# DLRM tower on one core: 16-bit indices, one plain chunk, later batches, gram fills in one run

## What was changed

The indices that are compared with row numbers are stored and loaded as 16-bit integers in place of 32-bit ones, in the same layout. The bounds of the first group's pieces move from 0, 2, 4, 6, 8 to 0, 1, 3, 5, 8, so `DIRECT` is 1 in place of 2, and the low part of a piece is made just after the one-hot of its first chunk. In the plan most batches come one to three chunks later. Each fill of 8 parts runs unbroken, where other steps stood between its halves, and those steps are gathered between the fills: around the last batches, layer 1 of tile 1 is split around batch 14, and the bottom part of tile 2 stands ahead of fill 6.

```diff
--- before.py
+++ after.py
@@ -24,6 +24,7 @@
 F32 = mybir.dt.float32
 F32R = mybir.dt.float32r
 I32 = mybir.dt.int32
+I16 = mybir.dt.int16
 ACT = mybir.ActivationFunctionType
 ALU = mybir.AluOpType
 
@@ -56,7 +57,7 @@
 IDS_BASE = [sum(len(ONE_HOT_GROUPS[i]) * OH_COLS[i] for i in range(g)) for g in range(GROUPS + 1)]
 
 
-BOUNDS = [[0, 2, 4, 6, 8]] + [[0, m // 2, m] for m in CHUNKS[1:]]
+BOUNDS = [[0, 1, 3, 5, 8]] + [[0, m // 2, m] for m in CHUNKS[1:]]
 PIECES = [len(bounds) - 1 for bounds in BOUNDS]
 
 
@@ -122,7 +123,7 @@
         raw = sb("raw", [OH_P, 2, MAX_COLS])
         hi = sb("hi", [OH_P, 2, MAX_COLS], F32R)
         lo = sb("lo", [OH_P, 2, MAX_COLS], F32R)
-        ids_bc = sb("ids_bc", [OH_P, IDS_BASE[GROUPS]], I32)
+        ids_bc = sb("ids_bc", [OH_P, IDS_BASE[GROUPS]], I16)
         row_no = {m: sb(f"row_no_{m}", [OH_P, m]) for m in sorted(set(CHUNKS))}
         one_hot = sb("one_hot", [OH_P, OH_RING, 2 * B], F32R)
         bottom_sb = sb("bottom_sb", [P, B])
@@ -549,8 +550,8 @@
                 g = max(i for i in range(GROUPS) if CHUNK_BASE[i] <= n)
                 c = n - CHUNK_BASE[g]
                 make_one_hot(g, c)
-                if g == 0 and c + 1 in BOUNDS[0][1:-1]:
-                    split_lo(0, BOUNDS[0].index(c + 1))
+                if g == 0 and c in BOUNDS[0][1:-1]:
+                    split_lo(0, BOUNDS[0].index(c))
                 if g > 0 and c == 1:
                     split_lo(g, 1)
                 if g + 1 < GROUPS and c == CHUNKS[g] - 1:
@@ -603,16 +604,14 @@
     def bottom(t):
         return [("bottom part", t)]
 
-    return (lookup(0, 0, 6) + batches(0) + lookup(0, 6) + lookup(1, 0, 3) + batches(1) + lookup(1, 3) + batches(2)
-            + lookup(2, 0, 5) + batches(3) + lookup(2, 5) + lookup(3, 0, 2) + batches(4) + lookup(3, 2, 7) + batches(5)
-            + lookup(3, 7) + lookup(4, 0, 4) + batches(6) + lookup(4, 4, 7) + batches(7) + lookup(4, 7)
-            + lookup(5, 0, 3) + fill(0, 0, 4) + lookup(5, 3, 4) + fill(0, 4) + lookup(5, 4, 5) + batches(8)
-            + fill(1, 0, 4) + lookup(5, 5, 6) + fill(1, 4) + lookup(5, 6, 8) + batches(9) + lookup(5, 8)
-            + batches(10) + bottom(0) + fill(2, 0, 4) + bottom(1) + batches(11) + fill(2, 4) + layer_1(0, 0)
-            + fill(3, 0, 4) + layer_1(0, 1) + fill(3, 4) + layer_1(0, 2) + batches(12)
-            + fill(4, 0, 4) + layer_2(0, 0, 1) + fill(4, 4) + layer_2(0, 2, 3) + fill(5, 0, 4) + batches(13)
-            + fill(5, 4) + batches(14) + layer_1(1, 0, 1) + batches(15) + layer_1(1, 2)
-            + fill(6, 0, 4) + layer_2(1, 0) + fill(6, 4) + bottom(2) + fill(7) + layer_2(1, 1)
+    return (lookup(0) + batches(0) + lookup(1, 0, 4) + batches(1) + lookup(1, 4) + lookup(2, 0, 1) + batches(2)
+            + lookup(2, 1, 6) + batches(3) + lookup(2, 6) + lookup(3, 0, 3) + batches(4) + lookup(3, 3) + batches(5)
+            + lookup(4, 0, 4) + batches(6) + lookup(4, 4, 7) + batches(7) + lookup(4, 7)
+            + lookup(5, 0, 4) + fill(0) + lookup(5, 4, 6) + batches(8) + fill(1) + lookup(5, 6, 8) + batches(9)
+            + lookup(5, 8) + batches(10) + bottom(0) + bottom(1) + batches(11) + fill(2) + layer_1(0, 0, 1)
+            + fill(3) + layer_1(0, 2) + batches(12) + layer_2(0, 0, 1) + fill(4) + layer_2(0, 2, 3) + batches(13)
+            + fill(5) + layer_1(1, 0, 1) + batches(14) + layer_1(1, 2) + batches(15)
+            + bottom(2) + fill(6) + layer_2(1, 0) + fill(7) + layer_2(1, 1)
             + fill(8) + layer_2(1, 2, 3)
             + layer_1(2) + bottom(3) + layer_2(2) + [("layer 2 bias",)] + layer_1(3) + layer_2(3))
 
@@ -657,7 +656,10 @@
 
     by_place = ids.reshape(P, TILES, F - 1)
     ids_rows = np.concatenate([by_place[:, t, GATHERED[:N_GATHERED[t]]] for t in range(TILES)], axis=1)
-    ids_cols = [by_tile(ids[:, f:f + 1])[0, start:] for group, start in zip(ONE_HOT_GROUPS, OH_FROM) for f in group]
+
+    low_half = np.ascontiguousarray(ids).view(np.int16).reshape(B, F - 1, 2)[:, :, 0]
+    ids_cols = [by_tile(low_half[:, f:f + 1])[0, start:]
+                for group, start in zip(ONE_HOT_GROUPS, OH_FROM) for f in group]
 
     arrays = {
         "ids_rows": ids_rows,
```

## The computation

```python
e = stack([tbl_f[ids[:, f]] for f in range(26)], axis=1)      # 512 x 26 x 128, 26 tables of fp32 rows
all_emb = concatenate([bottom_output[:, None, :], e], axis=1) # 512 x 27 x 128
gram = einsum('bfd,bgd->bfg', all_emb, all_emb)
z = gram[:, TRIU_I, TRIU_J]                                   # 351 pairs a sample
h = concatenate([z, bottom_output], axis=1)                   # 512 x 479
h = maximum(h @ W_top1 + b_top1, 0)                           # 512
h = maximum(h @ W_top2 + b_top2, 0)                           # 256
y = h @ W_top3                                                # 512 x 1
```

## Where the time went without the edit

| | |
|---|---|
| median of 3 runs (lowest to highest) | 106.93 us (106.78 to 313.02) |
| the profiled execution | 107.1 us, span 105.3 us |
| PE busy | 98.8 us, 94% |
| POOL busy | 63.5 us, 60% |
| DVE busy | 66.4 us, 63% |
| ACT busy | 54.4 us, 52% |
| mean DMA rate | 173 GB/s, 18.20 MB |
| chain that ended last | POOL 56%; PE 19%; issue 17%; DMA 5% |

### Profiler output for the unedited kernel

One profiled execution on the slowest core, in us unless ns is written; L12 is line 12 of the kernel. 1 busy time (PEld: TensorE's weight loads), 2 busy tenths in 40 slices (PEclk: granted clock), 3 DMA queues, 4 the chain that ended last, 5 costly groups with the idle time before them and its releaser, 6 DMA issues.

```text
span 105.3 us, 3340 instructions
## 1 busy us (share of the span) xinstructions
PE 98.8 (94%) x1474; PEld 81.2 (77%) x1474; DVE 66.4 (63%) x103; ACT 54.4 (52%) x68; POOL 63.5 (60%) x67
## 2 busy tenths in 40 slices
PE   4999999996999997999999999989999999999991
PEld 4964788884888885888878889869867898799880
DVE  0069999999799989986998662113625424532321
ACT  3124269967944990995280836532923853502020
POOL 3777787787877787778877777777777200002000
PEclk9999999999999999999999999999999999999999
DMA  2999999995993697214994225242343341140200
GB/s 32 258 365 362 377 311 329 328 360 183 291 397 136 190 325 286 50 33 119 268 352 140 62 56 181 76 119 56 105 145 103 80 142 29 54 142 11 60 0 1
DMA packets 10967, 18.20 MB, mean 173 GB/s; under 512 B 2303, under 2 KB 5169, under 8 KB 10845
## 3 DMA queue, kind: packets, MB, share of 16 engines
q1 hardware_dynamic: 8489, 13.32, 38.3%
q0 software_dynamic: 1904, 3.87, 13.0%
q10 hardware_dynamic: 560, 0.81, 2.6%
HBM read 16.49 MB, written 1.50 MB: 171 GB/s over the span
## 4 chain that ended last, share of the span: by engine, by line
POOL 56%; PE 19%; issue 17%; DMA 5%; DVE 0%; DVEq 0%
POOL rows_sb L297 56%; PE bank L392 8%; PE bank L409 6%; DMA rows_sb<-tbl,ids_sb 3%; PE bank L361 3%; PE bank L384 2%; DMA ids_sb<-ids_rows 2%; PE bank L339 1%; PE bank L401 0%; DVE pre_sb L541 0%; DVEq L111 0%
## 5 line engine op out<-in xcount | busy, mean ns | idle before, releaser
L297 POOL DMA_INDIRECT rows_sb<-tbl,ids_sb x58 | 62.0, 1069 | 18.8 <-issue 17.4
L509 DVE TENSOR_SCALAR one_hot<-ids_bc,row_no 128x1024 fp32r<-128x1024 int32 (+1 forms) x52 | 36.8, 745 | 9.2 <-DMA ids_bc<-ids_cols 5.9
L327 PE MATMUL bank<-one_hot,hi 128*128 128x512 f32 (+1 forms) x100 | 40.0, 400 | 0.1
L327 PE MATMUL bank<-one_hot,lo 128*128 128x512 f32 (+1 forms) x100 | 38.4, 384 | 0.0
L448 ACT ACTIVATE feat<-bank 128x512 f32<-128x512 f32 (+1 forms) x16 | 17.9, 1121 | 9.7 <-PE bank L339 9.7
L327 PEld LDWEIGHTS bank<-one_hot,hi 128*128 128x128 f32 x100 | 18.8, 188 | 4.0 <-DVE one_hot L509 0.4
L327 PEld LDWEIGHTS bank<-one_hot,lo 128*128 128x128 f32 x100 | 18.8, 188 | 3.5 <-issue 0.2
L518 DVE COPY gram_sb<-bank 32x432 f32<-32x432 f32 (+1 forms) x18 | 9.9, 549 | 15.2 <-PE bank L361 15.1
L433 ACT ACTIVATE hi<-raw 128x1024 fp32r<-128x1024 f32 (+2 forms) x13 | 13.1, 1048 | 8.7 <-DMA raw<-tbl 8.7
L361 PEld LDWEIGHTS bank<-feat 128*27 128x27 f32 x1024 | 11.6, 104 | 5.5 <-issue 4.1
L456 ACT ACTIVATE gram_sb<-bank 32x432 f32<-32x432 f32 (+1 forms) x18 | 8.7, 484 | 13.4 <-PE bank L361 13.3
(11 more groups left out here) (24 smaller groups left out, 37.8 us busy)
## 6 DMA issues: line engine op xcount, KB each, us to landing
raw<-tbl SPq DMA_DIRECT2D x12, 256.0 KB, 6.3
raw<-tbl SPq DMA_DIRECT2D x8, 320.0 KB, 5.5
ids_bc<-ids_cols SPq DMA_DIRECT2D x4, 512.0 KB, 5.0
gram_dump<-gram_sb SPq DMA_DIRECT2D x4, 364.5 KB
raw<-tbl SPq DMA_DIRECT2D x8, 128.0 KB, 4.2
rows_sb<-tbl,ids_sb POOLq DMA_INDIRECT x58, 4.2
w1p_sb<-w_pairs SPq DMA_DIRECT2D x1, 756.0 KB
ids_bc<-ids_cols ACTq DMA_DIRECT2D x1, 512.0 KB, 4.6
```

Of the source, the lines that this page charges most:

```text
L297: pool.indirect_dma_start(out=rows_sb[:, q % ROWS_RING, k, :], out_offset=None, in_=tables[GATHERED[s]][:, :], in_offset=bass.IndirectOffs ...
L327: last = pe.matmul(oh_bank[g % 2][e][:, OH_FROM[g]:], lhsT=part[:, g % 2, col:col + D], rhs=one_hots(g, c, e), start=(c == 0 and part is h ...
L509: dve.tensor_scalar(one_hots(g, c, 0, tabs), ids_bc[:, IDS_BASE[g]:IDS_BASE[g + 1]], row_no[CHUNKS[g]][:, c:c + 1], None, ALU.is_equal).th ...
```

## Timing with the edit

Slower: a run takes 2.7% more time than it did.

The changed kernel takes 108.93 us (median of 10 runs, 108.01 to 110.46), the kernel before 107.12 us in the same rounds. The ratio is 1.0267, with a 95% interval of 1.0187 to 1.0348: the kernel became slower, and whether by more than 2% the interval leaves open. The profiled execution took 108.47 us, with a span of 106.6 us against 105.3.

What follows compares the result with a forecast made beforehand. GpSimd, issuing gathers one after another, was taken as the bound up to 82 us. Saving 1.3 us behind the last gather gave 106.93 - 1.3 = 105.6, and a freer GpSimd 105.5 us, range 104.3 to 106.5.

Steps and rivals of the forecast that it cites:

- a saving of about 1.3 us behind the last gather: Fills 6 to 8: about 1.1 us for one step gone and about 0.2 us for one unbroken fill.
- what TensorE does before the last batch may go faster without moving the end; GpSimd's gathers are the bound: Up to 82 us: GpSimd issues gathers one after another and bounds the kernel; TensorE savings before the last gather lands gain nothing.
- The 3.65 us that were taken for the landing: Last gather: issued at 81.29, landing near 84.9 if it takes an earlier gather's 3.65 us; batch 15 transposed at 84.77.
- The terms ahead of batch 15: TensorE before batch 15: split chunk saves about 0.9 us, smaller index loads may start lookups some tenths earlier; pays for moved layer 1.
- behind batch 15 one step of 1.1 us disappears, and an unbroken fill saves 0.2 us: After batch 15: layer 1's last third (1.06 us) moves ahead, the bottom part (1.16 us) replaces it; fills 6 to 8 shorten.
- The allowance for unbroken fills: Fills 6 to 8: about 0.2 us saved for one unbroken fill, entered as an allowance.
- the way from fill 8 to the end is the same: After fill 8: dump, z, layer 1 and layer 2 take the same time as before.
- The strongest way to slower: One-hots on VectorE: 16-bit indices read at a lower rate than 745 ns; at double, 36.8 us more work, time near 125 us.
- the chance of 0.04: Whole kernel: chance given to becoming slower by over 2%, beside 0.79 for within 2% and 0.17 for faster.

## Looking back

### Why the prediction was wrong

The prediction was 105.5 us, within 104.3 to 106.5, from a saving of about 1.3 us behind the last gather. The kernel took 108.93 us against 107.12. Two steps failed: that the gathers alone set when the last batch is transposed, and that unbroken fills save 0.2 us.

**The main cause: TensorE stood still in and around the unbroken gram fills, waiting for its own instructions.** A fill is a run of 27-column products. A fill of 64 samples has 128 weight loads and 128 matmuls (two halves of 64 each, or one whole, by the kernel), and a half passes in 0.67 us when nothing is missing. The instructions are brought by a DMA queue in blocks; from one long pause to the next there are 256 of them. The Trainium skill, Advanced Engine Details and Errata, section ISA Cache, gives a cache line of 16 KB, 256 instructions; the trace agrees, with 11 transfers that sum to 0.18 MB, 16 KB each. When a block is fetched late, TensorE goes on only 2.1 to 2.9 us after its transfer has begun. In fills 6 to 8 of the last tile the pauses are 1.7 us where they were 0.4 before. What shows it:
- With the new order of TensorE's steps alone put on the old kernel the time was 1.0195 times that of before (1.0106 to 1.0283); with the old order put back in the changed kernel it was 0.9975 (0.9888 to 1.0062).
- With two samples in one product, half the instructions and the same columns, the changed kernel took 104.36 us, and the old kernel treated alike 106.87. Fills 6 to 8 went from 5.66 to 3.26 us, of which about 0.7 is that fewer instructions execute faster (2.68 us of fills without a pause became 1.94); the 1.7 us left is the pauses. The same sum for the kernel before, 5.43 - 2.68 - 1.09 for the bottom part - 1.26 for two steps of layer 2, leaves only 0.4 us of pauses there.
- With 28 more instructions ahead of the lookups the pause in fill 8 moved 14 weight loads ahead, from after 23 to after 9, though nothing that it could wait for had changed.

These show that the long pauses are waits for instructions. That steps of long instructions between the halves of a fill used to cover the fetch is the likely reason why the old order had shorter ones; it is argued from the two orders and not shown by a run of its own.

**Step "what TensorE does before the last batch may go faster without moving the end; GpSimd's gathers are the bound".** This failed, and already for the kernel before. The 3.65 us that were taken for the landing belong to the gather issued at 78.80, the last one of batch 14, and TensorE transposed that batch at 82.49, as its rows came. Batch 15 it did not wait for. The prediction put its landing near 84.9, which is later than its transposes at 84.77; in the trace the packets of the last gather end at 83.41 us. What lay between was TensorE's own work, two thirds of layer 1, 1.79 us. In the changed kernel the last gather was issued 0.84 us earlier and its packets end at 82.68, and batch 15 was transposed at 85.03, 0.26 us later than before. From batch 14 on TensorE's own work was the bound, so a step moved ahead of batch 15 was not free; it could only use up time that TensorE had won earlier. The chain of waits points the same way: GpSimd 56% before, 23% after.

How much it had won can be read off. Fill 5 began at 78.63 us in place of 78.97, with batch 13, 0.58 us, already behind it: 0.92 us ahead. From there to the end of fill 8 it took 13.54 us against 12.44, or 11.86 without batch 13, 1.68 us more for the same work: 1.32 in fills 6 to 8, 0.46 in two thirds of layer 1 (with a pause of 0.28 at the end of a block), 0.17 at the bottom part (with a wait of 0.20 for ScalarE's copy of batch 15), and 0.27 less in the other steps. So fill 8 ended 0.76 us later. Fill 5 adds nothing to this: it took 2.82 us to the next step, and 0.89 and 2.05 in halves before.

**The terms ahead of batch 15** were a split chunk that saves 0.9 us and indices that come some tenths earlier. With the old order of steps and both of these, fill 0 began at 54.89 us against 55.35; with the new order and neither, at 54.52; with all of it, at 54.83. The chunk itself saved about what was estimated, as it takes 1.04 us split in place of 1.86 plain. But the half microsecond of the changed kernel can't be put down to the indices and the chunk, as the gains do not add up.

**Step "behind batch 15 one step of 1.1 us disappears, and an unbroken fill saves 0.2 us".** The first half is true of the stretch: with pairs of samples fills 6 to 8 took 3.26 us against 4.49, 1.23 us less. In the changed kernel pauses took its place: 1.12 us inside fill 8 in place of 0.17, and 1.70 us for fill 6 in place of two halves of 0.67. The allowance for unbroken fills is the second term that failed: 0.2 us were to be saved, and pauses cost 1.3 us more than before. Taken by itself it had some truth, as an unbroken fill without a pause took 1.20 us in place of 1.34. It was the one term with no row behind it, and the row that spoke against it was in the old trace: fill 8 already stopped there after 22 of 64 matmuls, for 0.17 us, with "issue" as the only reason.

**Step "the way from fill 8 to the end is the same".** Nearly: it grew by 0.24 us, with a wait of 0.26 us for `z`.

**The strongest way to slower** was put at 16-bit indices read at half the rate. It did not happen: 744 ns a one-hot against 745. The Trainium skill, VectorE: DVE Perf Modes, section What auto-detection actually checks, says that the two-port double rate is taken where a single source and the destination are in SBUF and their outermost dimensions are both even or equal. The change leaves all of that as it was, and the two numbers agree. The true way to slower was not on the list, and the chance of 0.04 for it was far too small for a change that reordered the whole plan of the busiest engine.

Three things stay open. Which of the earlier fills sets the late supply is not known: with only the end of the plan put back the four runs took 107.49 to 110.12 us, too wide a spread to tell, and the pause in fill 8 was still 1.56 us. Nor is it known what decides when a block is asked for. For the same place in fill 8 the fetch began during the bottom part ahead of fill 7 in the kernel before (88.25 to 88.50 us) and inside fill 7 in the changed one (89.25 to 89.50), so it isn't a fixed number of instructions ahead. And the short gaps inside fill 5, some 0.2 us each in both kernels, are not at the ends of blocks; they are gone with pairs of samples, and their cause is open.

### What to carry to other kernels

Where TensorE works through hundreds of short products, count instructions as well as columns: look for idle time put down to "issue" inside such a run, and set the instruction queue's rows beside it. Merging such runs saves little (0.14 us a fill here) and can cost more than that in pauses; fewer and wider products took away the pauses and the time together (104.36 us in place of 108.93). Before a step is moved ahead of a wait, check that the engine really waits there: a row that starts right where the one before it ends has nothing to give.

### What the runs showed of the hardware

- The pause follows the place in the instruction stream and not the place in the computation: fill 8 stopped after 22 matmuls in the kernel before, in the changed one, with the new order of steps alone, and with the old end of the plan, for 0.17, 1.12, 1.41 and 1.56 us. With 28 more instructions ahead it stopped after 8.
- A wait for data can cost twice. In the old kernel with two samples in one product, TensorE stood idle for 3.54 us and then had a granted clock of 0.50, its level of 1.2 GHz, so that two thirds of layer 1 took 3.62 us in place of 1.95. The rows give the window, its length, busy time and count of TensorE's products, its weight loads, VectorE, ScalarE and GpSimd, then the granted clock, the DMA share and GB/s:

```profile
76.40:79.90 3.50, 0.04 (x4) 0.00 (x0) 1.20 (x2) 1.79 (x3) 2.74 (x3) 0.82 0.56 159
79.90:84.70 4.80, 4.72 (x22) 4.72 (x23) 0.00 (x0) 1.18 (x1) 0.10 (x1) 0.50 0.27 83
```

  By the Trainium skill, TensorE: Matmul & The Clock Gate, section Part 1: The HAM clock gate, the idle state passes 4 of 8 pulses; the 0.50 agrees.
- In the warm-up a weight load with its product took about 0.22 us whether the product had 128 columns (5.06 us for 22) or 64 (7.95 us for 36).
